# Row sums of the attention layer: one eight-column matmul in the rounded format in place of one four-column fp32 matmul

## The chip, the cores and the metric

The kernel runs on one core of a Trainium2 chip. The metric is device time in microseconds, the median over the runs. TensorE multiplies (PE in the profile, PEld for its weight loads), VectorE (DVE), ScalarE (ACT) and GpSimd (POOL) work element by element, SyncE (SP) issues nearly all the DMAs. Engines wait for each other through semaphores.

## The reference, cut to what matters

Two graph layers over 4096 nodes with 256 features. The change lies in the second one:

```python
q = x @ Wq.T + bq ; k = x @ Wk.T + bk ; v = x @ Wv.T + bv
a = q @ k.T / sqrt(256) + adj + adj
attn = softmax(a, axis=-1)
x = layernorm(x + attn @ v)
```

The softmax needs, for every one of the 4096 rows, the sum of its 4096 exponentials. The kernel divides by it at the very end, when the product with `v` is read.

## The kernel before, in words

**The rounded format.** Every large product is made of rounded fp32 pieces (`F32R`): a value is split into a high part (a rounded copy, made by ACT with a Copy) and a low part (value minus high part, made by DVE with `lo_part` or by POOL), and three products (high x high, high x low, low x high) stand for one exact one.

**Tiles.** The 4096 rows are 32 tiles `t` of 128 rows, two in flight (`slot` 0 and 1, `t = 2 * i + slot`). For one tile: `score` on PE makes 4 chunks of 1024 columns, 12 matmuls of 512 columns each; `add_adj` on DVE adds the adjacency and finds the maximum; `whole_max` joins the maxima; `exp` on ACT turns each chunk into exponentials and leaves the chunk's row sum in `row_sum_of[:, slot, c]`; SP deals the chunk out to another layout (`deal`, 4 DMAs); `transpose_p` on DVE turns 32x32 blocks. A turned chunk is two pieces of 512 columns: `pT_hi_part` on ACT makes the high part of both, `pT_lo` on POOL the low part of the first piece, `pT_lo` on DVE that of the second. `attend` on PE multiplies 8 pieces with `v`: for a group of pieces first all high parts (4 matmuls of 512 columns a piece, line 584), then all low parts (4 matmuls of 256 columns a piece, line 589). The buffer `pT_split` has room for 4 pieces, so ACT may write piece 0 of a tile only when the low pass of piece 4 of the tile before is through (`pv_done`).

**Row sums.** The 4 sums of a row stand in the order of the scores' layout. `move_sums` on PE (line 572) multiplies them with a permutation matrix `to_tile` and leaves them in `t_bank[slot]`, 4 columns, in fp32; `invert_sum` on DVE adds the 4 columns and takes the reciprocal; `residual` uses it.

**Order of the work.** Every engine's order is written out by hand in its own `step`. On PE a step of tile `t` is: `score` of tile `t+1`, chunks 0 and 1; `attend` of tile `t-1`, pieces 4 to 7; `score` of `t+1`, chunks 2 and 3; `move_sums(t)`; `attend` of `t`, pieces 0 to 3. On DVE it ends with `transpose_p(t, 0)`, `pT_lo(t, 0)`, `transpose_p(t, 1)`, `residual` and `residual_stats` of `t-1`, `pT_lo(t, 1)`, `add_adj` of `t+1` chunks 2 and 3, `whole_max(t+1)`, `invert_sum(t)`, `transpose_p(t, 2)`. On ACT: `exp` chunk 0, pieces 4 and 5 of `t-1`, `exp` 1, pieces 6 and 7, `exp` 2 and 3, then pieces 0 to 3 of `t`. The loop covers tiles 2 to 29; tiles 0, 1, 30 and 31 have steps of their own. In `last_steps` `move_sums(31)` stands behind the first of four parts of `attend`.

Of the kernel before, what the change touches and what calls it, by code (L numbers as in the profile page):

```python
# [32 lines left out]
N, D, P = 4096, 256, 128  # L33
TILES = N // P
HALVES = D // P
# [6 lines left out]
SC = 4  # L42
# [8 lines left out]
PP = HC // SC  # L51
# [5 lines left out]
HI, LO = 0, 1  # L57
# [11 lines left out]
def two_layers(nc, xT, x, adjT, adj, w0T, wq, wk, wvT, b0, bq, bk, bv, eye, to_tile_in, out):  # L69
# [46 lines left out]
    def little(name, shape, dt=F32):  # L116
        words = 1
        for n in shape[1:]:
            words *= n
        t = at(name, shape, dt, small[0])  # L120
        small[0] += (4 * words + 31) // 32 * 32
        return t

    to_tile = little("to_tile", [P, P])
    resid = little("resid", [P, 2, D])
    acc = little("acc", [P, 2, D])
    normed = little("normed", [P, 2, D])
    bq_col = little("bq_col", [P, HALVES])
    bk_col = little("bk_col", [P, HALVES])
    bz_col = little("bz_col", [P, HALVES])  # L130
    c_const = little("c_const", [P, 1])
    c_raw = little("c_raw", [P, TILES])
    c_all = little("c_all", [P, TILES])
# [11 lines left out]
    exp_bias = little("exp_bias", [P, 2, 1])  # L145
    row_sum_of = little("row_sum_of", [P, 2, SC])
    row_sum = little("row_sum", [P, 1])
    inv_sum = little("inv_sum", [P, 2, 1])

    with ExitStack() as ctx:  # L150
# [3 lines left out]
        def sem(name):  # L154
            return ctx.enter_context(nc.semaphore(name))
# [63 lines left out]
        pT_lo_pool = sem("pT_lo_pool")  # L219
        pT_lo_dve = sem("pT_lo_dve")  # L220
        pv_done = sem("pv_done")
        sum_moved = sem("sum_moved")
        sum_found = sem("sum_found")
        sum_inverted = sem("sum_inverted")
# [18 lines left out]
        def hold(engine, name, semaphore, value):  # L243
            engine.wait_ge(semaphore, value)
            engine.sem_inc(held[name], 1)
# [160 lines left out]
        def _(pe):  # L406
# [160 lines left out]

            def move_sums(t, slot):

                pe.wait_ge(p_ready, SC * (t + 1))  # L570
                need(pe, sum_found, t - 1)
                pe.matmul(t_bank[slot][:, 0:SC], to_tile[:, :], row_sum_of[:, slot, :],
                          start=True, stop=True).then_inc(sum_moved, 1)

            def attend(i, slot, c, chunks=1):
# [16 lines left out]
                    done.then_inc(pv_done, 1)  # L592

            pe.wait_ge(zv_ready, 4 * (GROUPS - 1))
            for c in range(SC):
                score(0, 0, c)

# [24 lines left out]
            def last_steps(i):  # L622

                score(i, 1, 0)
                attend(i - 1, 1, 2)
                score(i, 1, 1)
                score(i, 1, 2)
                attend(i - 1, 1, 3)
                score(i, 1, 3)
                attend(i, 0, 0)  # L630
                move_sums(2 * i, 0)
                for c in range(1, SC):
                    attend(i, 0, c)
                attend(i, 1, 0)
                move_sums(2 * i + 1, 1)
                for c in range(1, SC):
                    attend(i, 1, c)

            first_step()
            step(0, 1)  # L640
# [7 lines left out]
        def _(act):  # L648
# [42 lines left out]
            for h in range(HALVES):  # L691
                act.activation(w_split[:, 0, HI, h], t_bank[h][:, 0:D], ACT.Copy, scale=HALF_SCALE
                               ).then_inc(w_hi, 1)
            act.activation(w_split[:, 1, HI], w_raw[:, 3], ACT.Copy).then_inc(w_hi, 1)
            with act.Fori(1, TILES // 2) as i:
                a_tile(i, 0, True)
                a_tile(i, 1, True)
# [43 lines left out]
            def exp(t, slot, c):  # L741
                if c == 0:
# [2 lines left out]
                act.activation(s, s, ACT.Exp, bias=exp_bias[:, slot, :], scale=2.0,  # L745
                               accum_out=row_sum_of[:, slot, c:c + 1]).then_inc(p_ready, 1)

            def pT_hi_part(t, c, turned=None):
                act.wait_ge(pT_raw, SC * t + c // PP + 1)
                need(act, pv_done, HC * t + c - 3)  # L750
                turned = turned or pT
                act.activation(pT_split[:, c % 4, HI], turned[:, c % PP * GT:(c % PP + 1) * GT],  # L752
                               ACT.Copy).then_inc(pT_hi, 1)

            def step(t, slot):

                exp(t, slot, 0)
                for c in range(2 * PP, 3 * PP):
                    pT_hi_part(t - 1, c)
                exp(t, slot, 1)  # L760
                for c in range(3 * PP, HC):
                    pT_hi_part(t - 1, c)
                for c in range(2, SC):
                    exp(t, slot, c)
                for c in range(2 * PP):
                    pT_hi_part(t, c)

            for c in range(SC):
                exp(0, 0, c)
                if c == 1:  # L770
                    v_hi(GROUPS // 2 - 1, 1, o_bank)
            for c in range(2 * PP):
                pT_hi_part(0, c)
            step(1, 1)
            with act.Fori(1, TILES // 2 - 1) as i:
# [11 lines left out]
            exp(TILES - 1, 1, 2)  # L787
            hi_at_end(TILES - 1, 0)
            exp(TILES - 1, 1, 3)
            for c in range(1, SC):  # L790
                hi_at_end(TILES - 1, c)


# [1 line left out]
        def _(dve):  # L795
# [17 lines left out]
            def lo_part(out, whole, hi):  # L813
                return dve.tensor_tensor(out, whole, hi.bitcast(F32), ALU.subtract)  # L814
# [166 lines left out]
            def pT_lo(t, c, turned=None):  # L981

                turned = turned or pT
                dve.wait_ge(pT_hi, HC * t + PP * c + 2)
                lo_part(pT_split[:, (PP * c + 1) % 4, LO], turned[:, GT:2 * GT],
                        pT_split[:, (PP * c + 1) % 4, HI]).then_inc(pT_lo_dve, 1)

            def invert_sum(t, slot):
                dve.wait_ge(sum_moved, t + 1)
                dve.tensor_reduce(row_sum[:, :], t_bank[slot][:, 0:SC], AX_X, ALU.add).then_inc(sum_found, 1)  # L990
                dve.wait_ge(sum_found, t + 1)
                dve.reciprocal(inv_sum[:, slot, :], row_sum[:, :]).then_inc(sum_inverted, 1)

# [20 lines left out]
            def step(i, slot):  # L1014

                t = 2 * i + slot
                behind, ahead = (i - 1 + slot, 1 - slot), (i + slot, 1 - slot)
                pT_lo(t - 1, 2)
                transpose_p(t - 1, 3)
                add_adj(*ahead, 0)  # L1020
                pT_lo(t - 1, 3)
                add_adj(*ahead, 1)
                transpose_p(t, 0)
                pT_lo(t, 0)
                transpose_p(t, 1)
                residual(*behind)
                residual_stats(*behind)
                pT_lo(t, 1)
                add_adj(*ahead, 2)
                add_adj(*ahead, 3)  # L1030
                whole_max(t + 1, 1 - slot)
                invert_sum(t, slot)
                transpose_p(t, 2)

            def first_step():

                add_adj(0, 1, 0)
                for pair in range(2):
                    v_lo(GROUPS // 2 - 1, 1, pair, o_bank)
                add_adj(0, 1, 1)  # L1040
                transpose_p(0, 0)
                pT_lo(0, 0)
                transpose_p(0, 1)
                add_adj(0, 1, 2)
                pT_lo(0, 1)
                add_adj(0, 1, 3)
                whole_max(1, 1)
                transpose_p(0, 2)
                invert_sum(0, 0)

            def step_before_last(i):

                t = 2 * i
                pT_lo(t - 1, 2)
                transpose_p(t - 1, 3)
                add_adj(i, 1, 0)
                pT_lo(t - 1, 3)
                transpose_p(t, 0)
                add_adj(i, 1, 1)
                pT_lo(t, 0)  # L1060
                transpose_p(t, 1)
                add_adj(i, 1, 2)
                residual(i - 1, 1)
                residual_stats(i - 1, 1)
                add_adj(i, 1, 3)
                whole_max(t + 1, 1)
                pT_lo(t, 1)
                transpose_p(t, 2, turned_at_end[t, 2], after=2)
                transpose_p(t, 3, turned_at_end[t, 3], after=2)
                invert_sum(t, 0)  # L1070
                pT_lo(t, 2, turned_at_end[t, 2])

            def last_step(i):

                t = 2 * i + 1

                def turn(c):
                    transpose_p(t, c, turned_at_end[t, c], after=2)

                def lo(c):  # L1080
                    pT_lo(t, c, turned_at_end[t, c])

                turn(0)
                pT_lo(t - 1, 3, turned_at_end[t - 1, 3])
                turn(1)
                lo(0)
                turn(2)
                residual(i, 0)
                residual_stats(i, 0)
                lo(1)  # L1090
                turn(3)
                lo(2)
                lo(3)
                invert_sum(t, 1)

                dve.wait_ge(ln_newton, 4 * NEWTON_STEPS * (2 * TILES - 1))
                dve.wait_ge(out_stored[0], 16 * (TILES // 2 - 1))
                dve.tensor_scalar(normed[:, 0, :], acc[:, 0, :], mean_var[:, 0, 0:1], rstd[:, :],
                                  ALU.subtract, ALU.mult).then_inc(ln_done, 1)
# [215 lines left out]
```

## Time and profile before

| | before |
|---|---|
| median of 3 runs | 1170.53 us (1169.7 to 1171.44) |
| the profiled execution | 1171.26 us, of which the span is 1169.6 us |
| granted TensorE clock, mean | 0.998 |
| busy: PE / DVE / POOL / ACT | 1154.6 / 845.4 / 607.1 / 480.1 us |
| chain that ended last | PE 92% of the span |
| matmul records of `move_sums` (line 572) | 64, busy 8.9 us |

The span is the stretch that the profile covers; the execution's own time is 1.66 us more. PE is counted busy for 99% of the span, and the chain of work that ended last runs over PE for 92% of it; the other engines have idle time. The second layer's tiles run from about 440 us to the end.

### The profile page before, as it was taken

To read this page: it belongs to the slowest core of one execution; us is meant where nothing else is said; L and a number is where in the kernel's file an instruction comes from. 1 tells how busy PE (TensorE), PEld (TensorE's weight loads), DVE (VectorE), ACT (ScalarE), POOL (GpSimd) and SP (SyncE) were. 2 spreads that over 40 slices of the span, in tenths; PEclk is the share of its full clock that TensorE was granted. 3 is DMA by queue.
4 is the path that set the end of the run, shared out by engine and by line. 5 is a ranking of instruction groups with operands and counts; after the bars stand their busy time and mean duration, and the time that the engine had idled before them with its cause. 6 is when DMAs were issued, how large, how long until landed. Compare 5 with 4: busy or idle time off the path is not lost.

```text
span 1169.6 us, 23015 instructions
## 1 busy us (share of the span) xinstructions
PE 1154.6 (99%) x6276; PEld 999.2 (85%) x6276; DVE 845.4 (72%) x1642; ACT 480.1 (41%) x725; POOL 607.1 (52%) x1084
## 2 busy tenths in 40 slices
PE   9999999999999999999999999999999999999996
PEld 8888888888888898888888888888888888888885
DVE  7665665665656676788787787787877877778785
ACT  7434333343333353353443343353344344344342
POOL 0287777777777730254444453453444444444443
PEclk9999999999999999999999999999999999999999
DMA  8666666667675688999788878888878878878764
GB/s 267 219 216 233 220 218 233 217 221 234 215 232 189 190 247 230 209 223 222 215 218 202 215 219 202 205 227 212 201 220 218 206 212 219 208 208 220 208 175 85
DMA packets 152953, 249.28 MB, mean 213 GB/s; under 512 B 16544, under 2 KB 111520, under 8 KB 152928
## 3 DMA queue, kind: packets, MB, share of 16 engines
q1 hardware_dynamic: 148416, 236.65, 73.7%
q0 software_dynamic: 4512, 12.33, 3.2%
q8 instruction: 12, 0.20, 0.1%
q14 instruction: 13, 0.11, 0.0%
HBM read 160.83 MB, written 20.97 MB: 155 GB/s over the span
## 4 chain that ended last, share of the span: by engine, by line
PE 92%; DMA 3%; DVE 2%; SPq 1%; issue 1%; POOL 0%; ACT 0%; DVEq 0%; ACTq 0%; POOLq 0%
PE o_bank L476 20%; PE o_bank L584 18%; PE s_pair L409 11%; PE s_pair L410 11%; PE s_pair L411 11%; PE o_bank L479 10%; PE o_bank L589 10%; DMA x_raw<-in_xT 1%; DMA to_tile<-in_to_tile 1%; DMA dealt<-scores 1%; DMA adj_ring<-in_adj 1%; PE t_bank L504 1%; SPq L361 1%; PE t_bank L447 0%; DVE scores L953 0%
## 5 line engine op out<-in xcount | busy, mean ns | idle before, releaser
L1222 POOL TENSOR_TENSOR pT_split<-pT,pT_split 128x512 fp32r<-128x512 f32 x125 | 162.5, 1300 | 333.4 <-ACT pT_split L752 332.6
L476 PE MATMUL o_bank<-rhs_split,a_split 128*128 128x512 f32 x1024 | 321.7, 395 | 0.0
L584 PE MATMUL o_bank<-rhs_split,pT_split 128*128 128x512 f32 x1024 | 247.4, 393 | 0.4 <-ACT pT_split L752 0.4
L752 ACT ACTIVATE pT_split<-pT 128x512 fp32r<-128x512 f32 x250 | 144.2, 624 | 249.2 <-DVE pT L977 166.2
L814 DVE TENSOR_TENSOR pT_split<-pT,pT_split 128x512 fp32r<-128x512 f32 x125 | 156.7, 1253 | 110.5 <-ACT pT_split L752 107.8
L479 PEld LDWEIGHTS o_bank<-rhs_split,a_split 128*128 128x128 f32 x1024 | 192.4, 188 | 45.5
L584 PEld LDWEIGHTS o_bank<-rhs_split,pT_split 128*128 128x128 f32 x1024 | 189.4, 188 | 38.8 <-ACT pT_split L752 1.1
L682 ACT ACTIVATE a_split<-a_raw 128x1024 fp32r<-128x1024 f32 x128 | 135.5, 1061 | 210.2 <-DMA a_raw<-in_adjT 165.7
L745 ACT ACTIVATE scores<-scores,exp_bias 128x1024 f32<-128x1024 f32 x128 | 145.9, 1141 | 163.0 <-DVE exp_bias L970 163.0
L479 PE MATMUL o_bank<-rhs_split,a_split 128*128 128x256 f32 x1024 | 201.2, 278 | 0.0
L409 PE MATMUL s_pair<-x1T_split,z_tile 128*128 128x512 f32 x512 | 200.0, 391 | 0.0
L410 PE MATMUL s_pair<-x1T_split,z_tile 128*128 128x512 f32 x512 | 199.9, 390 | 0.0
L411 PE MATMUL s_pair<-x1T_split,z_tile 128*128 128x512 f32 x512 | 199.2, 389 | 0.0
L953 DVE CUSTOM_DVE_ANT_0 scores<-s_pair,adj_ring 128x512 f32<-128x512 f32 x252 | 161.0, 680 | 9.5 <-DMA adj_ring<-in_adj 5.3
L977 DVE STREAM_TRANSPOSE pT<-dealt 128x1024 f32<-128x1024 f32 x125 | 155.3, 1242 | 12.5 <-DMA dealt<-scores 4.1
L476 PEld LDWEIGHTS o_bank<-rhs_split,a_split 128*128 128x128 f32 x1024 | 155.9, 189 | 0.0
L814 DVE TENSOR_TENSOR a_split<-a_raw,a_split 128x1024 fp32r<-128x1024 f32 x128 | 148.5, 1220 | 1.9 <-ACT a_split L682 1.8
L589 PEld LDWEIGHTS o_bank<-rhs_split,pT_split 128*128 128x128 f32 x1024 | 132.2, 191 | 10.3 <-DVE pT_split L814 4.3
L589 PE MATMUL o_bank<-rhs_split,pT_split 128*128 128x256 f32 x1024 | 134.6, 283 | 3.8 <-DVE pT_split L814 3.7
L411 PEld LDWEIGHTS s_pair<-x1T_split,z_tile 128*128 128x128 f32 x512 | 96.2, 188 | 20.4
L409 PEld LDWEIGHTS s_pair<-x1T_split,z_tile 128*128 128x128 f32 x512 | 96.4, 188 | 18.4
L410 PEld LDWEIGHTS s_pair<-x1T_split,z_tile 128*128 128x128 f32 x512 | 96.4, 188 | 17.6
(114 smaller groups left out, 1080.5 us busy)
## 6 DMA issues: line engine op xcount, KB each, us to landing
a_raw<-in_adjT SPq DMA_DIRECT2D x128, 512.0 KB, 5.9
dealt<-scores SPq DMA_DIRECT2D x512, 128.0 KB, 3.4
adj_ring<-in_adj SPq DMA_DIRECT2D x126, 512.0 KB, 4.7
z_scratch<-z_stage SPq DMA_DIRECT2D x32, 256.0 KB, 3.4
z_tile<-z_scratch SPq DMA_DIRECT2D x32, 256.0 KB, 4.1
x_raw<-in_xT SPq DMA_DIRECT2D x8, 512.0 KB, 4.5
resid<-in_x SPq DMA_DIRECT2D x32, 128.0 KB, 2.3
x_scratch<-normed POOLq DMA_DIRECT2D x32, 128.0 KB, 2.2
```

The source lines that it names most:

```text
L409: pe.matmul(bank, left(HI), right(HI), start=first, stop=False)
L410: pe.matmul(bank, left(HI), right(LO), start=False, stop=False)
L411: return pe.matmul(bank, left(LO), right(HI), start=False, stop=last)
L476: pe.matmul(o_bank[slot][:, :], a_split[:, slot, c, HI, cols], rhs_split[:, jt, :, :], start=(jt == 0), stop=False)
L479: done = pe.matmul(o_bank[slot][:, D:2 * D], a_split[:, slot, c, LO, cols], rhs_split[:, jt, HI, :], start=False, stop=(jt == TILES - 1))
L584: pe.matmul(o_bank[slot][:, :], pT_split[:, piece % 4, HI, k, :], rhs_split[:, piece * GT + k, :, :], start=(piece == 0 and k == 0), stop= ...
L589: done = pe.matmul(o_bank[slot][:, D:2 * D], pT_split[:, piece % 4, LO, k, :], rhs_split[:, piece * GT + k, HI, :], start=False, stop=(pie ...
L745: act.activation(s, s, ACT.Exp, bias=exp_bias[:, slot, :], scale=2.0, accum_out=row_sum_of[:, slot, c:c + 1]).then_inc(p_ready, 1)
L814: return dve.tensor_tensor(out, whole, hi.bitcast(F32), ALU.subtract)
L953: dve.tensor_tensor_reduce(out=scores[:, slot, c * SCW:(c + 1) * SCW] .rearrange("p (a n) -> p a n", a=QUADS)[:, :, b * P:(b + 1) * P], in ...
L977: dve.transpose(turned[:, :, :].rearrange("p w (q i) -> p q w i", q=QUADS), dealt[:, c % DR].rearrange("p q (w i) -> p q w i", i=S)).then_ ...
L1222: pool.tensor_tensor(pT_split[:, PP * c % 4, LO], turned[:, 0:GT], pT_split[:, PP * c % 4, HI].bitcast(F32), ALU.subtract).then_inc(pT_lo_ ...
```

## The change

`move_sums` no longer multiplies in fp32. ACT makes a rounded copy of the 4 sums (`split_sums`, with semaphore `sum_hi`), DVE the rest (`sums_lo`, with semaphore `sum_ready`), and PE moves both, 8 columns, with a rounded copy `to_tile_r` of the permutation in one matmul. `invert_sum` adds 8 columns in place of 4. `move_sums` waits for `sum_ready` in place of `p_ready`. ACT copies `to_tile` once, early. `b_cols` joins three small buffers without changing what is in them. In `last_steps` `move_sums(31)` stands one place before the last part of `attend`, two parts later than before.

```diff
+    to_tile_r = little("to_tile_r", [P, P], F32R)
+    sum_split = little("sum_split", [P, 2, 2, SC], F32R)
...
             def move_sums(t, slot):
-                pe.wait_ge(p_ready, SC * (t + 1))
+                pe.wait_ge(sum_ready, t + 1)
                 need(pe, sum_found, t - 1)
-                pe.matmul(t_bank[slot][:, 0:SC], to_tile[:, :], row_sum_of[:, slot, :],
+                pe.matmul(t_bank[slot][:, 0:2 * SC], to_tile_r[:, :], sum_split[:, slot],
                           start=True, stop=True).then_inc(sum_moved, 1)
...
-                attend(i, 1, 0)
+                for c in range(SC - 1):
+                    attend(i, 1, c)
                 move_sums(2 * i + 1, 1)
-                for c in range(1, SC):
-                    attend(i, 1, c)
+                attend(i, 1, SC - 1)
...
+            act.activation(to_tile_r[:, :], to_tile[:, :], ACT.Copy).then_inc(to_tile_ready, 1)
...
+            def split_sums(t, slot):
+                hold(act, "scalar", p_ready, SC * (t + 1))
+                act.activation(sum_split[:, slot, HI], row_sum_of[:, slot, :], ACT.Copy).then_inc(sum_hi, 1)
...
                 for c in range(2, SC):
                     exp(t, slot, c)
-                for c in range(2 * PP):
+                pT_hi_part(t, 0)
+                split_sums(t, slot)
+                for c in range(1, 2 * PP):
                     pT_hi_part(t, c)
...
+            def sums_lo(t, slot):
+                dve.wait_ge(sum_hi, t + 1)
+                lo_part(sum_split[:, slot, LO], row_sum_of[:, slot, :], sum_split[:, slot, HI]).then_inc(sum_ready, 1)
...
-                dve.tensor_reduce(row_sum[:, :], t_bank[slot][:, 0:SC], AX_X, ALU.add).then_inc(sum_found, 1)
+                dve.tensor_reduce(row_sum[:, :], t_bank[slot][:, 0:2 * SC], AX_X, ALU.add).then_inc(sum_found, 1)
...
                 residual_stats(*behind)
                 pT_lo(t, 1)
+                sums_lo(t, slot)
                 add_adj(*ahead, 2)
```

The order on PE in the loop, where `move_sums` of an even tile stands between the last score matmuls and the first high parts. Before:

```order
L411 MATMUL s_pair<-x1T_split,z_tile 128x4x4x32
L570 REGISTER_ALU
L249 REGISTER_ALU [waits p_ready]
L572 MATMUL t_bank<-row_sum_of,to_tile 128x4 [waits sum_found]
L249 ISA [waits o_read]
L584 MATMUL o_bank<-rhs_split,pT_split 128x512 [waits pT_hi]
```

With the change (a line number is 4 more here):

```order
L415 MATMUL s_pair<-x1T_split,z_tile 128x4x4x32
L253 REGISTER_ALU [waits sum_ready]
L576 MATMUL t_bank<-sum_split,to_tile_r 128x8 [waits sum_found]
L253 ISA [waits o_read]
L588 MATMUL o_bank<-rhs_split,pT_split 128x512 [waits pT_hi]
```

The place is the same; the semaphore waited for is another one. On DVE, in the same step, between the statistics of the tile before and the adjacency of the next one. Before:

```order
L810 TENSOR_SCALAR guess<-half_bits 128x1 [waits ln_shifted]
L984 REGISTER_ALU
L814 TENSOR_TENSOR pT_split<-pT,pT_split 128x512 [waits pT_hi]
L949 ISA
L244 REGISTER_ALU [waits adj_loaded0]
L953 ISA scores,row_max_of<-s_pair,adj_ring 128x4x128 [waits s_product]
```

With the change (a line number is 16 more here):

```order
L826 TENSOR_SCALAR guess<-half_bits 128x1 [waits ln_shifted]
L1000 REGISTER_ALU
L830 TENSOR_TENSOR pT_split<-pT,pT_split 128x512 [waits pT_hi]
L830 TENSOR_TENSOR sum_split<-row_sum_of,sum_split 128x4 [waits sum_hi]
L965 ISA
L248 REGISTER_ALU [waits adj_loaded0]
L969 ISA scores,row_max_of<-s_pair,adj_ring 128x4x128 [waits s_product]
```

One small subtraction is added behind `pT_lo(t, 1)`. On ACT, the first pieces of tile `t` behind its last two exponentials. Before:

```order
L745 ACTIVATE scores,row_sum_of<-scores,exp_bias 128x1024 x2
L749 ISA
L249 ISA [waits pT_raw]
L752 ACTIVATE pT_split<-pT 128x512 [waits pv_done]
L249 REGISTER_ALU [waits pT_raw]
```

With the change:

```order
L751 ACTIVATE scores,row_sum_of<-scores,exp_bias 128x1024 x2
L759 ISA
L253 ISA [waits pT_raw]
L762 ACTIVATE pT_split<-pT 128x512 [waits pv_done]
L248 REGISTER_ALU
L756 ACTIVATE sum_split<-row_sum_of 128x4 [waits p_ready]
L253 REGISTER_ALU [waits pT_raw]
```

The small copy stands between the high parts of pieces 0 and 1.

## Rows read from the trace of the kernel before

**Rows 1.** The page: busy time by engine; the last chain by engine.

```profile
PE 1154.6 (99%) x6276; PEld 999.2 (85%) x6276; DVE 845.4 (72%) x1642; ACT 480.1 (41%) x725; POOL 607.1 (52%) x1084
...
PE 92%; DMA 3%; DVE 2%; SPq 1%; issue 1%; POOL 0%; ACT 0%; DVEq 0%; ACTq 0%; POOLq 0%
```

**Rows 2.** Chain that ended last, one tile: start us, us, what.

```profile
711.79 0.12 PE t_bank L572 x2
711.91 3.75 PE o_bank L584 x16
...
717.57 0.23 PE s_pair L409
...
723.04 3.63 PE o_bank L584 x16
...
728.58 0.23 PE s_pair L409
```

**Rows 3.** Weight loads of line 572: shapes, count | busy us, mean ns | idle before.

```profile
L572 PEld LDWEIGHTS t_bank<-row_sum_of,to_tile 128*128 128x128 f32 x64 | 11.8, 188 | 2.3
```

**Rows 4.** Timeline of weight loads at tile 12: start us, us, engine, line, operation.

```profile
733.66 0.41 PEld L572 LDWEIGHTS t_bank<-row_sum_of,to_tile 128*128 128x128 f32 x2
734.00 0.77 PEld L584 LDWEIGHTS o_bank<-rhs_split,pT_split 128*128 128x128 f32 x4
```

**Rows 5.** Timeline of DVE before the same place, tile 12.

```profile
728.36 1.37 DVE L814 TENSOR_TENSOR pT_split<-pT,pT_split 128x512 fp32r<-128x512 f32 x1 [2.60 <-ACT pT_split L752]
729.82 1.25 DVE L977 STREAM_TRANSPOSE pT<-dealt 128x1024 f32<-128x1024 f32 x1
730.99 0.44 DVE L1001 SCALAR_TENSOR_TENSOR acc<-o_bank,inv_sum,resid 128x256 f32<-128x256 f32 x1
...
733.27 0.69 DVE L814 TENSOR_TENSOR pT_split<-pT,pT_split 128x512 fp32r<-128x512 f32 x1
733.88 0.68 DVE L953 CUSTOM_DVE_ANT_0 scores<-s_pair,adj_ring 128x512 f32<-128x512 f32 x1
```

**Rows 6.** Timeline of ACT and of POOL, tile 12.

```profile
727.18 1.15 ACT L752 ACTIVATE pT_split<-pT 128x512 fp32r<-128x512 f32 x2 [3.19 <-PE o_bank L589]
...
727.89 1.30 POOL L1222 TENSOR_TENSOR pT_split<-pT,pT_split 128x512 fp32r<-128x512 f32 x1 [5.06 <-ACT pT_split L752]
...
733.50 0.51 POOL L1151 TENSOR_TENSOR newton_a<-guess 128x1 f32<-128x1 f32 x1 [0.32 <-DVE guess L810]
```

**Rows 7.** Waits from 460 to 1120 us: us in total, times, longest.

```profile
ACT pT_split L752 <- PE o_bank L589: 77.9, 25, 3.3
```

**Rows 8.** The nearest small operations on DVE and ACT, by line.

```profile
L970 DVE TENSOR_TENSOR exp_bias<-c_all,row_max 128x1 f32<-128x1 f32 x32 | 5.1, 159 | 1.1
...
L745 ACT ACTIVATION_READ_ACCUMULATOR scores<-scores,exp_bias 128x1 f32 x128 | 23.7, 185 | 0.0
```

**Rows 9.** Timeline near the end: DVE, PEld and POOL.

```profile
1145.21 0.65 DVE L814 TENSOR_TENSOR pT_split<-pT,pT_split 128x512 fp32r<-128x512 f32 x1
...
1145.92 0.54 PEld L589 LDWEIGHTS o_bank<-rhs_split,pT_split 128*128 128x128 f32 x4 [0.50 <-DVE pT_split L814]
...
1161.14 1.02 PEld L589 LDWEIGHTS o_bank<-rhs_split,pT_split 128*128 128x128 f32 x8 [0.54 <-POOL pT_split L1222]
...
1134.74 0.20 POOL L1151 TENSOR_TENSOR newton_a<-guess 128x1 f32<-128x1 f32 x1 [1.12 <-DVE guess L810]
```

**Rows 10.** Timeline of PE and DVE at tiles 2, 13 and 29.

```profile
511.29 0.28 PE L572 MATMUL t_bank<-row_sum_of,to_tile 128*128 128x4 f32 x2
...
513.11 0.68 DVE L953 CUSTOM_DVE_ANT_0 scores<-s_pair,adj_ring 128x512 f32<-128x512 f32 x1
...
756.75 0.68 DVE L953 CUSTOM_DVE_ANT_0 scores<-s_pair,adj_ring 128x512 f32<-128x512 f32 x1
...
1112.31 0.28 PE L572 MATMUL t_bank<-row_sum_of,to_tile 128*128 128x4 f32 x2
...
1112.26 0.68 DVE L953 CUSTOM_DVE_ANT_0 scores<-s_pair,adj_ring 128x512 f32<-128x512 f32 x1
```

More of the change, by code:

```diff
@@ L127, in two_layers @@
     normed = little("normed", [P, 2, D])
-    bq_col = little("bq_col", [P, HALVES])
-    bk_col = little("bk_col", [P, HALVES])
-    bz_col = little("bz_col", [P, HALVES])
+    b_cols = little("b_cols", [P, 3, HALVES])
+    bq_col, bk_col, bz_col = b_cols[:, 0], b_cols[:, 1], b_cols[:, 2]
     c_const = little("c_const", [P, 1])
@@ L221, in two_layers @@
         pv_done = sem("pv_done")
+        to_tile_ready = sem("to_tile_ready")
+        sum_hi = sem("sum_hi")
+        sum_ready = sem("sum_ready")
         sum_moved = sem("sum_moved")
@@ L594, in _ @@
             pe.wait_ge(zv_ready, 4 * (GROUPS - 1))
+            pe.wait_ge(to_tile_ready, 1)
             for c in range(SC):
@@ L771, in _ @@
                     v_hi(GROUPS // 2 - 1, 1, o_bank)
-            for c in range(2 * PP):
+            pT_hi_part(0, 0)
+            split_sums(0, 0)
+            for c in range(1, 2 * PP):
                 pT_hi_part(0, c)
@@ L789, in _ @@
             exp(TILES - 1, 1, 3)
-            for c in range(1, SC):
+            hi_at_end(TILES - 1, 1)
+            split_sums(TILES - 1, 1)
+            for c in range(2, SC):
                 hi_at_end(TILES - 1, c)
@@ L1045, in first_step @@
                 pT_lo(0, 1)
+                sums_lo(0, 0)
                 add_adj(0, 1, 3)
@@ L1067, in step_before_last @@
                 pT_lo(t, 1)
+                sums_lo(t, 0)
                 transpose_p(t, 2, turned_at_end[t, 2], after=2)
@@ L1091, in last_step @@
                 turn(3)
+                sums_lo(t, 1)
                 lo(2)
```

## The prediction, made before the changed kernel had run

> **What bounds the kernel now.** I read the page first, then the chain that ended last, then a timeline of every engine over one tile, then the waits. The page shows PE busy for 99% of the span and the last chain on PE for 92% of it [rows 1]. In the chain, tiles repeat: `move_sums` stands at 511.29 us for tile 2 and at 1112.31 us for tile 29, so 27 periods take 601.02 us, 22.26 us each, without a gap on PE [rows 10]. Whatever is added to PE's own sequence in the loop is added to the time, once a tile; what the other engines do costs nothing as long as it lands before PE asks for it. So two questions decide: what does the old matmul cost on PE, and is the new operand ready when PE gets there?
>
> **What the old matmul costs.** Two stretches of the chain hold the same 16 matmuls of line 584 and 16 of line 589, one with `move_sums` ahead of them, one without. With it: 717.57 - 711.79 = 5.78 us. Without: 728.58 - 723.04 = 5.54 us [rows 2]. The move costs 0.24 us a tile. The weight loads say why. There are 64 of them for 32 moves [rows 3], two for each fp32 matmul. The first runs under the last score matmul (733.66). The second starts 0.22 us later (0.41 less its own 0.19), and the first load of line 584 follows it by about 0.11 us, at 734.00 [rows 4]. A 4-column matmul hides no weight load, so two loads of about 0.11 us lie bare: the second of the move and the first of line 584; with 0.02 us of change-over that is the 0.24 us.
>
> **What the new matmul costs.** In the rounded format a matmul has one weight load: the chain counts 16 records of line 584 for the 16 matmuls of four pieces [rows 2], where each fp32 move has two. Eight columns hide no load either, so one bare load remains: 0.11 us. Bounds: 0 (it hides fully) to 0.24 us (it is as dear as the old one). I take 0.11 to 0.12. Taken alone the edit gives back 0.12 to 0.13 us a tile.
>
> The Trainium skill, in FP8 and Floating Point Precision, section TensorE Precision Notes, says that a true fp32 product goes through the array four times. The trace has two loads and two matmul records for each [rows 3]; by the page three passes would go in place of one, and the gain could be up to three quarters of the 0.24 us. The measured 0.24 us is the whole, so this moves the gain by at most 0.06 us a tile.
>
> **Is the operand ready?** Before, PE waited for `p_ready`, which ACT gave long ahead. Now it waits for `sums_lo` on DVE, which stands behind `pT_lo(t, 1)`. That subtraction starts at 733.27 us and the next DVE operation at 733.88 us [rows 5]. PE's weight load for the move runs at 733.66 us [rows 4]. So `sums_lo` can't even begin when PE wants its result. Its price step by step: start 733.88; the nearest small DVE operation of two tensors takes 0.16 us [rows 8], which gives 734.04; from the end of a DVE subtraction (1145.21 + 0.65) to the weight load that waits for it (1145.92) there are 0.06 us [rows 9], which gives 734.10.
>
> POOL may add to it. Its first Newton operation takes 0.20 us when left alone [rows 9], but 0.51 us at 733.50, beside `pT_lo(t, 1)`, and it ends at 734.01 [rows 6]. It waited for DVE, and is then ahead of `sums_lo`, which would end between 0 and 0.13 us later. I take 0.05. The Trainium skill, in SBUF - State Buffer, section Who interferes with whom, has the rule: a DVE instruction with two SBUF inputs and a POOL instruction that reads SBUF exclude each other for the whole instruction, and the one issued first wins. `sums_lo` has two such inputs. By that rule it would end at the late end, 0.13 us, and 27 tiles would be 2.2 us slower than with the value I take. The trace agrees that the two subtractions stretch one another (1.37 us for 0.69) [rows 5].
>
> So the load of the move goes from 733.66 to 734.15, and line 584 streams two bare loads after it: 734.15 + 0.22 = 734.37. Before: 733.66 + 0.23 (the last score matmul) + 0.24 = 734.13. Net 0.24 us slower for an even tile; in odd tile 29 DVE's next operation stands at 1112.26, 0.18 us behind PE's load (1112.31 - 0.23) and not 0.22 [rows 10], so I take 0.23 us a tile as a rounded mean, a little above the middle because an even tile waits in an instruction of its own ahead of the load.
>
> **Why the wait comes back every tile.** A late operand costs once only if the late chain catches up. This one starts on PE. ACT writes piece 0 at 727.18 after 3.19 us of waiting for PE's low pass, line 589 [rows 6]; that wait comes 25 times in this stretch [rows 7]. From there: ACT 0.6 us, POOL's low part 727.89 to 729.19 [rows 6], DVE's low part, stretched, to 729.73, transpose 729.82, `residual` 730.99, statistics, `pT_lo(t, 1)` 733.27 [rows 5], `sums_lo` 734.10. PE meanwhile runs the other 12 matmuls of the low pass and 24 score matmuls. Both sides start from the same event, so a PE that waits shifts both, and the 0.23 us returns in each of the 27 tiles 3 to 29: 27 x 0.23 = 6.2 us.
>
> **The copy on ACT.** `split_sums` stands between pieces 0 and 1 and takes about 0.19 us (the nearest small ACT operation) [rows 8], so piece 1 is late by that. DVE's low part of piece 1 starts at 728.36 but can't finish before POOL is through: it ends at 729.73, 0.54 us behind POOL's 729.19 [rows 5, 6]. With the copy it would start at about 728.55, still while POOL runs, and end at the same time. POOL needs piece 0 only. Cost 0, bounds 0 to 0.19 us a tile; I take 0, since the cover (0.64 us of POOL time) is three times the delay.
>
> **Tiles 0 to 2.** Here DVE lags, as it is still catching up from the first adjacency loads. At tile 2 the operation behind `pT_lo(2, 1)` starts at 513.11 us while the move stands at 511.29 (its load 0.23 us earlier, 511.06) [rows 10]. With the change: 513.11 + 0.16 + 0.06 + 0.05, and 0.1 for the small operations that tiles 0 and 1 add on DVE: 513.48, line 584 at 513.70; before 511.06 + 0.23 + 0.24 = 511.53. PE is 2.2 us late at tile 2, paid once and in place of what tiles 0 and 1 cost before it. Bounds: 1.5 to 3.
>
> **The rest.** A slow DMA put DVE late at tile 13 (756.75, where 22.26 us behind 733.88 it would be 756.14) [rows 5, 10]. Before, this cost nothing; now such an event costs PE 0.6 us. One for every second execution: 0.3 us. At the end `sums_lo(30)` stands ahead of a transpose on the last chain: 0.1 us. The later `move_sums(31)`, one bare load, is hidden by the 0.54 us that PE waits for POOL at 1161.14 [rows 9]. `to_tile_r` is one ACT copy in a stage where ACT idles; `b_cols` and the 8-column reduce cost 0.
>
> **Sum.** 6.2 + 2.2 + 0.3 + 0.1 = 8.8 us on the profiled execution, 1171.26 us (span 1169.6 and 1.66 around it): 1180.1 us. That execution is 0.73 us above the median of its runs, so the predicted median is 1179.3 us, 0.75% slower.
>
> **The rivals.**
>
> - *The copy passes through.* If DVE's low part of piece 1 does end later by ACT's 0.19 us, the chain is longer by it in 27 tiles, 5.1 us: 1184.4 us. For: it is on the chain. Against: its end follows POOL's.
> - *The matmul is still two loads.* The change then doesn't do what it says: 0.11 us more in 28 tiles, 3.1 us: 1182.4 us. Against: no rounded matmul here has two.
> - *The chain catches up.* The place is ACT's wait for PE. If the chain to `sums_lo` has slack of its own from tile 3 on, and doesn't start from PE's low pass, PE pays the 2.2 us once and then runs behind a ready operand: -0.13 x 27 = -3.5 us and 2.2 + 0.4: 1169.6 us, no change.
> - *The operand is in time.* Faster: if DVE's low part of piece 1, started later, is no longer stretched by POOL, it ends near 728.55 + 0.69 = 729.24 in place of 729.73, and `sums_lo` lands at about 733.66, just when PE wants it. This decides from 0.44 us on. PE then gains 0.13 us in 27 tiles, 3.5 us, and with less lag in the first tiles: 1167 us. Against: POOL holds on until 729.19.
>
> **How the numbers follow.** Forecast 0.70; copy passes through 0.10; two loads 0.03; chain catches up 0.07; operand in time 0.10. The forecast's own range: 27 tiles at 0.15 to 0.35 us (the hand-off and POOL's part at their ends, 4.1 to 9.5 us) and 1.5 to 3.5 us for the rest: 1176.1 to 1183.5 us. The range that is to hold 8 times in 10 takes in the two dearer rivals and reaches part of the way to the cheap ones: 1173 to 1186. A measurement of this kernel can tell about 0.2% (2.3 us) from no change. Slower 0.82: the forecast and the first two rivals, less 0.01. Faster 0.10: the last rival. Same 0.08: the third, and that 0.01.
>
> **What would show it.** Right: the period is 22.47 to 22.5 us; `move_sums` is one load and one matmul; PE shows about 28 idle stretches of some 0.4 us ahead of it, ended by DVE's subtraction; DVE's `pT_lo(t, 0)` still ends 0.54 us behind POOL; the first high parts of tile 2 are some 2.2 us later than before. Wrong: a period of 22.13 us (the operand is in time, or the chain catches up), or one above 22.6 us (the copy passes through). If `sums_lo` starts over 0.1 us behind the end of the DVE operation before it, POOL's part was sized too small. What makes all of it fall is a chain that doesn't hang on PE's low pass.

## The result: 0.55% slower, and the profile after

| | before | after |
|---|---|---|
| median, same chip | 1170.12 us (1169.64 to 1171.44, 4 runs) | 1177.01 us (1176.21 to 1179.29, 4 runs) |
| the profiled execution | 1171.26 us, span 1169.6 | 1179.29 us, span 1177.6 |
| period of a tile in the loop | 22.26 us | 22.43 us (odd tiles), 22.54 us (even tiles) |
| matmul records of `move_sums` | 64 | 32 |

The ratio of the times is 1.0055, with a 95% interval of 1.0043 to 1.0066: 5.0 to 7.7 us more. The forecast was a median of 1179.3 us, 8.8 us above the 1170.5 us of before's first three runs; the measured difference is 6.9 us. The direction and the place are as forecast, and the size is about a fifth smaller. The granted clock is 0.998 in both, so the clock plays no part.

The page of the changed kernel, parts 1 and 4 (it stands against [rows 1]):

```profile
PE 1159.9 (98%) x6244; PEld 994.0 (84%) x6244; DVE 844.9 (72%) x1674; ACT 483.2 (41%) x758; POOL 606.6 (52%) x1084
...
PE 91%; DMA 3%; DVE 2%; SPq 1%; issue 1%; ACT 0%; DVEq 0%; ACTq 0%
```

PE is still the engine that sets the end, and the shares hardly moved: DVE has 2% of the chain now and had 2% before. So these two lines don't show what changed. PE's busy time grew by 5 us although it has 32 matmuls fewer. It has not more to do: ends of matmuls are modelled in this profile, and a matmul that has waited shows as a longer one (0.27 us for eight columns, where the same matmul without a wait takes 0.17 us in lo_early below). Whoever wants to see a wait on PE must look at starts.

The timeline of PE at tile 12 of the changed kernel (start, duration, engine, line, operation; an x count joins instructions), from the last score matmul before the move to the first one behind `attend`:

```profile
735.81 0.39 PE L415 MATMUL s_pair<-x1T_split,z_tile 128*128 128x512 f32 x1
736.30 0.27 PE L576 MATMUL t_bank<-sum_split,to_tile_r 128*128 128x8 f32 x1
736.43 3.94 PE L588 MATMUL o_bank<-rhs_split,pT_split 128*128 128x512 f32 x16
740.21 2.08 PE L593 MATMUL o_bank<-rhs_split,pT_split 128*128 128x256 f32 x16
742.12 0.40 PE L413 MATMUL s_pair<-x1T_split,z_tile 128*128 128x512 f32 x1
```

and the same stretch of before:

```profile
733.66 0.39 PE L411 MATMUL s_pair<-x1T_split,z_tile 128*128 128x512 f32 x1
733.89 0.28 PE L572 MATMUL t_bank<-row_sum_of,to_tile 128*128 128x4 f32 x2
734.02 3.90 PE L584 MATMUL o_bank<-rhs_split,pT_split 128*128 128x512 f32 x16
737.76 2.08 PE L589 MATMUL o_bank<-rhs_split,pT_split 128*128 128x256 f32 x16
739.67 0.40 PE L409 MATMUL s_pair<-x1T_split,z_tile 128*128 128x512 f32 x1
```

From start to start this stretch takes 742.12 - 735.81 = 6.31 us against 739.67 - 733.66 = 6.01 us. Before, the move started 0.23 us behind the last score matmul, which is one matmul's pace; now it starts 0.49 us behind it. In odd tiles the stretch is 6.16 to 6.18 us. The rest of the period is unchanged (742.12 to the next tile's last score matmul at 758.37 is 16.25 us, and 739.67 to 755.92 before), so the whole loss of the loop sits here.

The weight loads of the changed kernel name the cause (tiles 12 and 29; the bracket is the idle time before the load, and what ended it):

```profile
736.29 0.19 PEld L576 LDWEIGHTS t_bank<-sum_split,to_tile_r 128*128 128x128 f32 x1 [0.52 <-issue]
736.41 1.24 PEld L588 LDWEIGHTS o_bank<-rhs_split,pT_split 128*128 128x128 f32 x6
...
1118.48 0.19 PEld L576 LDWEIGHTS t_bank<-sum_split,to_tile_r 128*128 128x128 f32 x1 [0.41 <-DVE sum_split L830]
```

There is one load for the move where [rows 4] had two, and line 588 follows 0.12 us behind it. The load itself has moved from the moment of the last score matmul to 0.49 us behind it in even tiles and 0.38 us in odd ones. In odd tiles the trace names DVE's `sums_lo` as what ended the wait. In even tiles it says "issue": there the wait for `sum_ready` is an instruction of its own in PE's queue, ahead of the load (in tile 12 it stands at 736.21 and takes 0.03 us). DVE's timeline shows that it is the same wait:

```profile
730.61 1.27 DVE L830 TENSOR_TENSOR pT_split<-pT,pT_split 128x512 fp32r<-128x512 f32 x1 [2.78 <-ACT pT_split L762]
...
735.40 0.69 DVE L830 TENSOR_TENSOR pT_split<-pT,pT_split 128x512 fp32r<-128x512 f32 x1
736.01 0.16 DVE L830 TENSOR_TENSOR sum_split<-row_sum_of,sum_split 128x4 fp32r<-128x4 f32 x1
736.08 0.69 DVE L969 CUSTOM_DVE_ANT_0 scores<-s_pair,adj_ring 128x512 f32<-128x512 f32 x1
```

`sums_lo` runs from 736.01 to 736.17 and the load follows at 736.29. The last score matmul had started at 735.81: PE's operand did not yet exist, as the prediction had it.

The waits of the changed kernel between 460 and 1125 us (total, times, longest):

```profile
ACT pT_split L762 <- PE o_bank L593: 93.5, 29, 3.5
...
PEld t_bank L576 <- DVE sum_split L830: 7.7, 16, 1.1
PEld t_bank L576 <- issue: 7.3, 14, 0.5
```

PE's weight load waits 30 times, 16 of them under DVE's name and 14 under "issue". The idle time is 15.0 us, but not all of it is loss, for a part lies under the last score matmul: in tile 12 the load waits 0.52 us, and the stretch is 6.31 us against 5.93 us in lo_early, where nothing waits, so 0.38 us of it is lost.

### The profile page after: what moved, and what is told of

It reads as the page before. It is cut to its first block, busy times and chain, and to the rows that moved or that the text cites. A ratio compares the mean times of both kernels' runs of the same rounds, so it can differ in the third digit from the quotient of the medians.

```text
span 1177.6 us, 23062 instructions
## 1 busy us (share of the span) xinstructions
PE 1159.9 (98%) x6244; PEld 994.0 (84%) x6244; DVE 844.9 (72%) x1674; ACT 483.2 (41%) x758; POOL 606.6 (52%) x1084
## 4 chain that ended last, share of the span: by engine, by line
PE 91%; DMA 3%; DVE 2%; SPq 1%; issue 1%; ACT 0%; DVEq 0%; ACTq 0%
PE o_bank L480 20%; PE o_bank L588 18%; PE s_pair L413 10%; PE s_pair L414 10%; PE s_pair L415 10%; PE o_bank L483 10%; PE o_bank L593 9%; DMA dealt<-scores 1%; DMA x_raw<-in_xT 1%; PE t_bank L576 1%; SPq L365 1%; PE t_bank L508 1%; DMA to_tile<-in_to_tile 1%; DMA adj_ring<-in_adj 1%; DVE pT_split L830 0%
## 5 line engine op out<-in xcount | busy, mean ns | idle before, releaser
L762 ACT ACTIVATE pT_split<-pT 128x512 fp32r<-128x512 f32 x250 | 147.1, 624 | 255.3 <-DVE pT L993 161.9
L830 DVE TENSOR_TENSOR pT_split<-pT,pT_split 128x512 fp32r<-128x512 f32 x125 | 154.3, 1234 | 122.9 <-ACT pT_split L762 120.0
```

## The experiments

The theory: the eight-column matmul itself is cheaper, and the time is lost because `sums_lo` stands where it is on DVE, 0.2 us too late for PE in every tile. The rivals: the small operations on ACT and DVE lengthen the other chain; or the new matmul brings nothing. Each edit is made to the changed kernel.

**The subtraction earlier (lo_early).** `sums_lo` moves ahead of `residual`, in the steps of tiles 0 to 30; nothing is left out or added.

```diff
                 transpose_p(t, 1)
+                sums_lo(t, slot)
                 residual(*behind)
                 ...
                 pT_lo(t, 1)
-                sums_lo(t, slot)
```

> The changed kernel with sums_lo moved ahead of residual on VectorE, so that it ends about 2.5 us earlier in each tile. Theory (PE pays for a wait on a VectorE chain that starts from its own low pass): the weight load of move_sums no longer waits, the period falls from 22.48 to about 22.13 us, below the 22.26 us of the kernel before, and the time to about 1166.5 us (1170.1 less 0.13 in some 28 tiles). Rival (the rounded matmul itself, or the small operations on ACT and DVE, are what makes the changed kernel slower): time stays near 1177 us and the period above 22.3 us.

Measured: 1167.44 us (1166.12 to 1169.2, 8 runs) against 1170.62 us of before in the same job, ratio 0.9967 (0.9955 to 0.9979): faster than before by 0.33%, and faster than the change as made by 0.9%. The weight loads at tile 12:

```profile
731.14 0.19 PEld L415 LDWEIGHTS s_pair<-x1T_split,z_tile 128*128 128x128 f32 x1
731.37 0.19 PEld L576 LDWEIGHTS t_bank<-sum_split,to_tile_r 128*128 128x128 f32 x1
731.59 0.53 PEld L588 LDWEIGHTS o_bank<-rhs_split,pT_split 128*128 128x128 f32 x3
```

and DVE's and PE's side of it, with the move of 17 tiles later:

```profile
728.69 0.12 DVE L830 TENSOR_TENSOR sum_split<-row_sum_of,sum_split 128x4 fp32r<-128x4 f32 x1
...
731.59 0.17 PE L576 MATMUL t_bank<-sum_split,to_tile_r 128*128 128x8 f32 x1
731.62 3.92 PE L588 MATMUL o_bank<-rhs_split,pT_split 128*128 128x512 f32 x16
...
1108.54 0.17 PE L576 MATMUL t_bank<-sum_split,to_tile_r 128*128 128x8 f32 x1
```

The subtraction is ready 2.6 us before the load starts, no idle time stands in brackets, and the load runs 0.23 us behind the one before it. The period is (1108.54 - 731.59) / 17 = 22.17 us, 0.31 us less than with the subtraction in its place and 0.09 us less than before. The place of one operation of 0.16 us is the whole difference between a slower kernel and a faster one.

**The small operations alone (small_ops_alone).** PE multiplies the 4 columns in fp32 again and waits for `p_ready`; ACT and DVE still make the two parts, which nobody reads.

```diff
-                pe.wait_ge(sum_ready, t + 1)
+                pe.wait_ge(p_ready, SC * (t + 1))
...
-                pe.matmul(t_bank[slot][:, 0:2 * SC], to_tile_r[:, :], sum_split[:, slot],
+                pe.matmul(t_bank[slot][:, 0:SC], to_tile[:, :], row_sum_of[:, slot, :],
...
```

`invert_sum` adds 4 columns again, here and in the next two experiments.

> As wait_alone, but move_sums waits for p_ready as before the change: ACT's copy and DVE's subtraction are made beside it and nobody waits for them. Theory: both lie under other work, period 22.26 us, 1170.1 us within 0.5. Rival (ACT's copy lengthens the chain that PE waits for, or DVE's slot is dear): period up by up to 0.19 us, up to 1175 us.

Measured: 1170.74 us (10 runs), ratio 0.9997 (0.9988 to 1.0007), period 22.26 us. PE's two loads and DVE's `sums_lo` at tile 12:

```profile
732.17 0.41 PEld L576 LDWEIGHTS t_bank<-row_sum_of,to_tile 128*128 128x128 f32 x2
...
732.38 0.16 DVE L830 TENSOR_TENSOR sum_split<-row_sum_of,sum_split 128x4 fp32r<-128x4 f32 x1
```

The added operations cost nothing while PE doesn't wait for them. They don't lengthen DVE's chain either: `sums_lo` starts 0.21 us behind the load, and before the change DVE's operation in that place started 733.88 - 733.66 = 0.22 us behind it [rows 4, 5]. That takes the first rival away. The rows show also how small the miss is: with PE at its old pace the subtraction starts 0.21 us behind the load that would need it.

**The wait alone (wait_alone).** The same fp32 matmul of 4 columns, but behind the wait for `sum_ready`; the low part isn't used.

```diff
                 pe.wait_ge(sum_ready, t + 1)
                 need(pe, sum_found, t - 1)
-                pe.matmul(t_bank[slot][:, 0:2 * SC], to_tile_r[:, :], sum_split[:, slot],
+                pe.matmul(t_bank[slot][:, 0:SC], to_tile[:, :], row_sum_of[:, slot, :],
...
```

> The changed kernel, but move_sums multiplies the four fp32 sums as before (the split sums are made and not used). Only the wait for sums_lo and the small operations are left of the change. Theory: weight load 0.43 to 0.49 us late, no saving: period 22.26 + 0.35 (two bare loads stay) = 22.6 us and about 1180 us, some 3.3 us slower than the changed kernel. Rival (the rounded matmul is what costs): period back to 22.26 us and 1170 us.

Measured: 1180.27 us (1178.26 to 1182.18, 4 runs), ratio 1.0071 (1.0051 to 1.009), mean period 22.58 us. Its load at tile 12:

```profile
738.68 0.30 PEld L576 LDWEIGHTS t_bank<-row_sum_of,to_tile 128*128 128x128 f32 x2 [0.53 <-issue]
```

The wait costs 22.58 - 22.26 = 0.32 us a tile by itself; the rounded matmul gives 22.58 - 22.48 = 0.10 us of that back. Each part of the net 0.22 us is thus measured.

**The rounded matmul without the wait (high_only).** PE moves only the 4 high columns and waits for ACT's copy. The low parts are left out, DVE makes none.

```diff
-                pe.wait_ge(sum_ready, t + 1)
+                pe.wait_ge(sum_hi, t + 1)
...
-                pe.matmul(t_bank[slot][:, 0:2 * SC], to_tile_r[:, :], sum_split[:, slot],
+                pe.matmul(t_bank[slot][:, 0:SC], to_tile_r[:, :], sum_split[:, slot, HI],
...
```

> move_sums moves only the high parts, 4 columns, in the rounded format, and waits for ACT's copy, which is there 5 us ahead; the low parts of the sums are left out, and DVE makes none. This is the matmul's own price without a late operand. Theory: one bare weight load in place of two, period 22.13 to 22.14 us, 1166.5 us. Rival (a rounded matmul of few columns is no cheaper than the fp32 one): period 22.26 us, 1170.1 us.

Measured: 1167.92 us (12 runs), ratio 0.9973 (0.9962 to 0.9985), period 22.17 us. PE from the last score matmul before the move to the next one behind `attend`:

```profile
732.33 0.39 PE L415 MATMUL s_pair<-x1T_split,z_tile 128*128 128x512 f32 x1
732.56 0.17 PE L576 MATMUL t_bank<-sum_split,to_tile_r 128*128 128x4 f32 x1
...
738.26 0.40 PE L413 MATMUL s_pair<-x1T_split,z_tile 128*128 128x512 f32 x1
```

The stretch takes 738.26 - 732.33 = 5.93 us, and the same 5.93 us in lo_early with eight columns: four or eight columns make no difference. The stretch with the other pieces of `attend`, which has no move ahead of it, is 5.77 us in every kernel. So the rounded move costs 0.16 us and the fp32 one 0.247 us; the gain of the matmul is 0.087 us a tile, 2.3 us over 27.

**The changed kernel again (after_again).**

> The changed kernel once more, timed in five rounds with a second trace. Theory: the period stays 22.43 and 22.53 us for odd and even tiles; the loop's 27 tiles cost 5.9 us and tiles 0 to 2 about 1.9 us against a kernel that does the same small operations and waits for nothing; time 1176 to 1178.5 us. A DMA that is late in one execution (2.0 us of waiting for the adjacency at tile 31 in the first trace) need not come back. Rival (the end of the program is slower for a reason of its own, by the moved move_sums(31) or the subtraction ahead of the last ones): the same 2 us wait is there again.

Measured: 1177.76 us (5 runs) against 1170.76 us of before, ratio 1.006 (1.0046 to 1.0074), and 22.478 us a period, against 22.481 us in its first trace.

**The subtraction later (lo_later).**

```diff
                 pT_lo(t, 1)
-                sums_lo(t, slot)
                 add_adj(*ahead, 2)
+                sums_lo(t, slot)
                 add_adj(*ahead, 3)
```

> The changed kernel with sums_lo one place later on VectorE, behind the two halves of chunk 2's adjacency addition, which take 1.22 us. Theory (chain from PE's low pass, a wait that returns in each tile): the whole 1.22 us come on top in each tile, period 22.48 + 1.2 = 23.7 us, some 35 us in 28 tiles, about 1212 us. Rival (the late chain catches up, so PE pays once): period about 22.5 us and one step of 1 to 2 us at the first tile, 1179 us.

Measured: 1212.97 us (1212.44 to 1214.51, 4 runs), ratio 1.0366 (1.035 to 1.0381), mean period 23.70 us. Its waits from 460 to 1150 us:

```profile
ACT pT_split L762 <- PE o_bank L593: 138.6, 56, 3.6
...
PEld t_bank L576 <- DVE sum_split L830: 24.6, 15, 2.5
PEld t_bank L576 <- issue: 24.4, 14, 1.7
```

`add_adj` of a chunk takes two operations of 0.61 us from start to start (736.08 to 736.69 in the changed kernel), 1.22 us. The period grew by 23.70 - 22.48 = 1.22 us. So the whole delay of `sums_lo` is paid in every period, and nothing on DVE's side catches up. The chain that ended last shows why. In tile 12 of this run it goes from PE's low pass over ACT and DVE back to PE's move:

```profile
742.23 0.49 PE o_bank L593 x4
...
743.47 0.53 ACT pT_split L762
...
744.02 1.28 DVE pT_split L830
...
750.74 0.09 DVE sum_split L830
...
750.94 0.27 PE t_bank L576
```

The work that leads to `sums_lo` starts with ACT's wait for PE's low pass, line 593, so it comes later when PE comes later. This is the run that speaks most against *the chain catches up*.

**The waits in another order (waits_swapped).** An even tile's load waits 0.07 us longer behind `sums_lo` than an odd one's. The guess was that it came from the order in which the two waits are written.

```diff
-                pe.wait_ge(sum_ready, t + 1)
                 need(pe, sum_found, t - 1)
+                pe.wait_ge(sum_ready, t + 1)
```

> The changed kernel with the two waits of move_sums written in the other order, so that in even tiles too the wait for sum_ready stands on the matmul and not in an instruction of PE's queue ahead of it. In the trace of the changed kernel the weight load starts 0.124 us behind the end of sums_lo in even tiles and 0.053 us in odd ones. Theory: the separate wait costs that 0.07 us; even periods fall to the odd ones' 22.43 us or near it, 14 x 0.07 = 1.0 us less than after_again. Rival: even and odd tiles differ because the chain is longer on one slot (VectorE's operation starts 0.02 us later), and nothing changes.

Measured: 1178.35 us (5 runs), ratio 1.0063 (1.0049 to 1.0077), periods 22.41 and 22.56 us. DVE and PE's load at tile 12:

```profile
736.23 0.16 DVE L830 TENSOR_TENSOR sum_split<-row_sum_of,sum_split 128x4 fp32r<-128x4 f32 x1
...
736.50 0.19 PEld L576 LDWEIGHTS t_bank<-sum_split,to_tile_r 128*128 128x128 f32 x1 [0.51 <-issue]
```

The load starts 0.12 us behind the subtraction's end, as before the edit. The expectation fell: the even periods didn't come down. The even tiles still have the wait for `sum_ready` as a separate instruction of PE's queue (at 736.43 here), so the edit didn't bring about what it meant to, and the loop can't tell the two explanations apart. Tiles 0 and 30 can, for they are even too but have steps of their own. In the changed kernel they have no separate instruction, and the load stands 0.053 us behind the subtraction, as in odd tiles; in waits_swapped tile 30 has one, and the distance is 0.117 us. So the 0.07 us goes with the separate instruction and not with the slot. No run takes that instruction out of the loop.

**The subtraction on GpSimd (low_on_pool).** POOL makes the low parts of the sums right behind its low part of piece 0; DVE makes none.

```diff
             def turn(t, i, slot, again):
                 pT_lo(t, 0)
+                sums_lo(t, 1 - slot)
                 pT_lo(t, 1)
```

> The changed kernel with the low part of the sums made by GpSimd, right behind its low part of piece 0, some 3.5 us ahead of PE. Theory: no wait on PE, period as in lo_early, 22.17 us, 1167.4 us. Rival (the port that GpSimd and VectorE share: one more GpSimd operation holds off VectorE's low part of piece 1 by about 0.2 us and with it the chain): VectorE's operations from there are 0.2 us later, but PE waits for none of them before the move, so still 22.17 us; only if something else was just in time does the period rise above that.

Measured: 1168.21 us (11 runs), ratio 0.9982 (0.9969 to 0.9996), period 22.17 us. The group of the new operation, and its surroundings:

```profile
L1247 POOL TENSOR_TENSOR sum_split<-row_sum_of,sum_split 128x4 fp32r<-128x4 f32 x32 | 20.4, 637 | 0.0
```

```profile
724.62 1.29 POOL L1242 TENSOR_TENSOR pT_split<-pT,pT_split 128x512 fp32r<-128x512 f32 x1 [4.99 <-ACT pT_split L762]
725.87 0.65 POOL L1247 TENSOR_TENSOR sum_split<-row_sum_of,sum_split 128x4 fp32r<-128x4 f32 x1
...
725.19 1.27 DVE L830 TENSOR_TENSOR pT_split<-pT,pT_split 128x512 fp32r<-128x512 f32 x1 [2.62 <-ACT pT_split L762]
```

A second way to the same period: it isn't DVE's place that counts but when the result lands. The operation shows as four times as long on POOL (0.64 us for 0.15 us), and it costs nothing, for POOL has the time. Most of that length is waiting: 31 of the 32 lie under a large subtraction of DVE, as the one at 725.87 does, and last until 0.06 us behind its end. The one with no DVE operation beside it, in tile 31, takes 0.22 us:

```profile
1146.44 0.22 POOL L1247 TENSOR_TENSOR sum_split<-row_sum_of,sum_split 128x4 fp32r<-128x4 f32 x1
```

DVE's low part ends at 726.46, 0.55 us behind POOL's 725.91, as without the edit.

## Why the prediction was right, and where it was not

**PE pays a wait that returns in every tile: right.** The net was forecast at 0.23 us a tile and measured at 0.22 us (22.48 - 22.26). The cause is separated from both sides: without the wait 22.17 us (lo_early, high_only, low_on_pool), with the wait and without the matmul 22.58 us, with `sums_lo` 1.22 us later 1.22 us more. The anchor that the prediction named, ACT's wait for PE's low pass, is there in every kernel: 25 waits of up to 3.3 us before [rows 7], 29 of up to 3.5 us after, 56 of up to 3.6 us in lo_later, whose last chain runs through it. *The chain catches up* is refuted by lo_later, and the period never comes down to 22.17 us in the changed kernel.

**The terms under the 0.23 us: three sizes were off, to both sides, and the sum came out near, which is luck in part.** Even tiles lose 22.54 - 22.26 = 0.28 us and odd ones 0.17 us, where the prediction had 0.24 us for an even tile.

- *The matmul's gain* was taken at 0.12 to 0.13 us and is 0.087 us. The step that failed is the one that made the whole cost out of bare weight loads. One bare load of 0.11 us is there, but several of the first matmuls of line 588 behind the small one also stand 0.229 to 0.236 us apart where 0.227 us is the pace, which adds some 0.04 us. The new matmul's 0.16 us, forecast at 0.11 to 0.12 us, stays inside the stated bounds of 0 to 0.24 us.
- *The hand-off* was taken at 0.06 us and is 0.053 us in odd tiles, but 0.124 us in even ones. The prediction had put "an instruction of its own" into the rounding of its mean; it is worth 0.07 us in every second tile.
- *POOL's part* was taken at 0.05 us and is nothing. `sums_lo` takes 0.16 us, much as in tiles 0 and 30 of the same trace, where no POOL operation runs beside it (0.149 and 0.153 us), and starts at once behind `pT_lo(t, 1)`, beside this POOL operation, which ends at 736.15:

```profile
735.64 0.51 POOL L1175 TENSOR_TENSOR newton_a<-guess 128x1 f32<-128x1 f32 x1 [0.31 <-DVE guess L826]
```

The Trainium skill, in SBUF — State Buffer, section Who interferes with whom, has it that a DVE instruction with two SBUF inputs and a POOL instruction that reads SBUF shut each other out for their whole length. By it `sums_lo` would have come 0.14 us later, and this trace shows no such delay: both records are under way between 736.01 and 736.15. The measurement decides on the cost; how the two share those 0.14 us can't be read from it, since spans on POOL are rough. Where a 512-column subtraction takes part, the traces agree: DVE's takes 1.27 us beside POOL's and 0.69 us alone, and ends 0.55 us behind POOL's, and POOL's small one in low_on_pool takes 0.65 us beside DVE's and 0.22 us alone.

**The copy on ACT costs nothing: right.** ACT and POOL at tile 12, after the change:

```profile
729.33 0.63 ACT L762 ACTIVATE pT_split<-pT 128x512 fp32r<-128x512 f32 x1 [3.27 <-PE o_bank L593]
729.86 0.19 ACT L756 ACTIVATE sum_split<-row_sum_of 128x4 fp32r<-128x4 f32 x1
729.96 0.61 ACT L762 ACTIVATE pT_split<-pT 128x512 fp32r<-128x512 f32 x1
...
730.03 1.29 POOL L1246 TENSOR_TENSOR pT_split<-pT,pT_split 128x512 fp32r<-128x512 f32 x1 [5.15 <-ACT pT_split L762]
```

DVE's low part of piece 1 ends at 730.61 + 1.27 = 731.88, 0.56 us behind POOL's end (731.32), as forecast from [rows 5, 6]. In small_ops_alone DVE's operation behind `pT_lo(t, 1)` starts 0.21 us behind PE's load, against 0.22 us before, where a copy that passed through would have made it 0.41 us. *The copy passes through* is refuted. *Two loads* is too: 32 records in place of 64.

**Tiles 0 to 2: the size nearly right, for a wrong reason.** Against small_ops_alone, which has the same small operations and no wait, PE lost 1.87 us over these tiles (its last matmul before the move of tile 0 starts 0.17 us earlier, 467.77 against 467.94, and the second matmul of `attend` at tile 2 1.70 us later, 511.95 against 510.25): 0.72 us at tile 0, 0.88 at tile 1, 0.25 at tile 2, with rounding. The prediction had 2.2 us, all of it at tile 2, where it read that DVE lagged "from the first adjacency loads". Lag there was, but of that one execution. Before and after, DVE's wait for an adjacency transfer ahead of tile 2:

```profile
493.67 0.69 DVE L953 CUSTOM_DVE_ANT_0 scores<-s_pair,adj_ring 128x512 f32<-128x512 f32 x1 [2.45 <-DMA adj_ring<-in_adj]
```

```profile
491.18 0.69 DVE L969 CUSTOM_DVE_ANT_0 scores<-s_pair,adj_ring 128x512 f32<-128x512 f32 x1 [1.01 <-DMA adj_ring<-in_adj]
```

That wait was 2.45 us in the execution that the prediction read and 1.01 us in the other. The term came from a disturbed place of a single trace; tiles 0 and 1, which pay most, have no price of their own in it. What it said would be seen, the first high parts of tile 2 some 2.2 us later than before, is not seen: `attend` of tile 2 starts only 0.2 us later than in the disturbed trace of before. That 2.2 us stands near 1.87 us is luck.

**The slow DMA and the tail: not confirmed.** In the first trace of the changed kernel tile 30 shows just such an event: DVE waits 2.03 us for a transfer at 1143.26, and the load of `move_sums(30)` is 2.47 us late.

```profile
1143.26 0.69 DVE L969 CUSTOM_DVE_ANT_0 scores<-s_pair,adj_ring 128x512 f32<-128x512 f32 x1 [2.03 <-DMA adj_ring<-in_adj]
```

In after_again the wait isn't there and that load isn't late, yet from the second matmul of `attend` of tile 29 to the end it takes 57.9 us, against 58.7 us in the first trace, 56.8 us before, and 56.6 to 58.8 us in the other kernels. These scatter by more than the 0.3 and 0.1 us that the prediction set; so the terms are neither shown nor refuted. That a late transfer in the loop reaches PE is seen once: in waits_swapped DVE waits 1.36 us for one at 671.49, and the next period is 22.61 us in place of 22.56 us. That is 0.05 us and not 0.6 us; the wait that the prediction's case came from was longer (1.84 us at 737.02). The later `move_sums(31)` was hidden, as forecast: its load follows the last score matmul at once.

**The sum.** The loop gives 27 x 0.22 = 5.9 us and the first tiles 1.9 us: 7.8 us by the traces, against 8.8 us forecast. Measured are 5.0 to 7.7 us in the first job and 5.4 to 8.7 us in the second, 6.9 and 7.0 us between the medians. Of the miss of about 2 us, 0.3 us is the loop, 0.3 us tiles 0 to 2, 0.4 us the two small terms. The remaining 0.9 us isn't accounted for; it is of the size of the scatter of the last stage and of the first tiles, which no run here resolves. The two profiled executions alone stand 8.0 us apart, close to the forecast, but by other terms: 6.0 us in the loop, 1.0 us in tiles 0 to 2 (before had its late transfer there), 1.9 us in the last stage, and 0.8 us less ahead of the move of tile 0.

**The rival on the other side** was priced with 1167 us for an operand in time. It wasn't what happened, but it is what lo_early makes happen (1167.44 us). Its gain per tile was over-priced (0.13 us for 0.087 us), and part of lo_early's 3.2 us lies outside the loop, where 27 x 0.087 us is 2.3 us.

## What to carry to other kernels

When an operand on the critical engine gets a new producer, compare two times in the trace before counting any gain: when the consumer starts now, and when the last operation ahead of the new producer ends. If the producer's chain begins with a wait for the consumer itself, lateness isn't paid once but in every period, here 1.22 us for 1.22 us. And then look where the producer could stand: here its inputs were ready some 6 us earlier (ACT's copy ends at 730.05, `sums_lo` starts at 736.01), and moving it turned +0.6% into -0.3%.

## What the runs showed of the chip

- A tiny matmul in a stream of 512-column ones costs a slot of its own: 0.16 us in the rounded format with 4 or with 8 columns, 0.247 us in fp32 with 4.
- From the end of a DVE operation to the weight load that waits for it: 0.053 us, and 0.117 to 0.124 us in the tiles where PE's queue has a separate wait instruction; for those of the loop the trace then says "issue" and not DVE.
- A subtraction of 128x4 takes 0.12 to 0.16 us on VectorE. On GpSimd it took 0.22 us once with VectorE idle, and 0.65 us beside a VectorE subtraction of 128x512. A subtraction of 128x512 takes 1.29 us on GpSimd and 0.69 us on VectorE; when VectorE's starts beside GpSimd's it takes 1.27 us and more.
